# A two-layer graph and expert kernel on eight cores: the first group's x1 in two banks, norms signalled block by block, and new places for the steps

## Chip, cores and metric
One Trainium2 chip, all 8 cores, one launch. The 64 graphs are split over the cores, 8 each, and the cores exchange nothing. The metric is the device time of the slowest core in microseconds.

## What is computed
x is (64, 128, 128) and adj (64, 128, 128), all float32. Two layers follow one another, each a graph step and an expert step on layer-normalised input, each with a residual.

```python
# layer 0, on xn = layernorm(x); the graph step adds to x
h  = (1 + eps) * xn + adj @ xn
x1 = x + relu(h @ W1 + b1) @ W2 + b2
# experts 0: scores of 8, the two best unweighted, on layernorm(x1)
x2 = x1 + sum_e mask[e] * (gelu(n @ W1[e] + b1[e]) @ W2[e] + b2[e])
# layer 1 graph: five fixed groups of 25 tokens, normalised adjacency, two convolutions, fused
x3 = x2 + sum_g softmax(fusion_w)[g] * graph_conv2(layernorm(x2))
# experts 1: softmax, two best, weights renormalised, plus the tokens themselves
out = x3 + n + sum_e combine[e] * (gelu(n @ w1[e] + b1[e]) @ w2[e] + b2[e])
```
The surrounding function that chains the four parts is left out here; the residuals and norms above are those of the kernel. eps, W1, b1, W2 and b2 differ from part to part.

## The kernel before
Each core has 8 blocks of 128 tokens by 128 features, taken in four groups of two (`SIZE`, `GROUPS`). Per group the front runs: statistics of x_in and their power -0.5 on GpSimd (`norm_stats`, `rstd_pow`), normed blocks (`norm_apply`), (1 + eps) times the identity added to adj (`adj_eye`), agg0 on TensorE, its copy on ScalarE, two hidden halves (`hid0`), x1 (`x1_mm`: a bias matmul of two rows, ones times the high and low part of b2, then eight matmuls), the residual addition (`x1_add`), statistics and norm again, and transposes (`xt_mm`) whose result is split into a high part in fp32r (`xt_hi`, ScalarE) and a rest (`xt_lo`, VectorE). Weights of the expert steps arrive in pieces of 512 columns and are split in the same way (`split`: w_hi on ScalarE, w_lo on VectorE).

The expert part is a list of 56 steps, `STEPS`: 32 of layer 0 (four groups by eight experts, each with two hidden chunks), 16 of layer 1 on packs of three blocks, 8 on the packed rest. Step i issues `z_mm` (three matmuls a chunk: high by high, low by high, high by low) into one of two z banks, ScalarE makes the gelu, `y_mm` follows two steps later (`LAG`) into one of three y banks, and VectorE accumulates three loop turns later (`acc`), scaled by the pick's weights. A z bank is free after its gelu, a y bank after its accumulation. b2 of the experts comes in by `rows`, `b2mix` and `b2add`, which need b2_diag in two parts (ScalarE's `b2_high` at L408, VectorE's `b2_rest`); the profile calls the tiles b_diag and b_part.

All other work is put beside the expert steps by hand-fixed tables, one for each engine: `PE_PLACES`, `ACT_PLACES`, `DVE_PLACES`, `POOL_PLACES`. An entry (step, n, i, part) is issued on its engine behind quarter `part` of loop turn i; -1 is before the loop. Every engine runs its entries in order, so an entry that waits holds all behind it. SyncE issues the loads in a fixed order: x_in and adj of group 0, g0_w1, group 1, g0_w2, group 2, weight pieces 0, 6, 1, group 3, 7, 2, 8, b2_diag, and then the rest. Fillers (`warm`, `keep_warm`) are matmuls on zeros with no reader, to keep TensorE busy while it waits.

Lines that the text uses: L353 and L354 loads of x_in and adj; L408 ScalarE's copies; L417 gelu; L430 hidden layer; L517 power; L582 accumulation; L625, L628, L630 statistics; L636 normed blocks; L646 adj_eye; L652 to L654 the parts of the bias row; L664 x1 addition; L671 xt_lo; L788 w_lo; L850, L851, L854 z; L876 y; L889 agg0; L896 hid0; L908 bias of x1; L915 x1; L928 transposes; L1033 fillers.

## Time and profile before

| what | value |
|---|---|
| median of 3 runs | 123.07 us (122.88 to 123.18) |
| the profiled execution's own time | 123.78 us |
| its span, slowest core (3) | 122.0 us |
| spans of the cores | 120.6 to 122.0 us |
| TensorE busy | 115.7 us, 95% |
| VectorE busy | 93.5 us, 77% |
| ScalarE busy | 59.7 us, 49% |
| GpSimd busy | 18.7 us, 15% |
| moved by DMA | 7.68 MB |

Each core has a span of its own, from its first to its last instruction; the time is that of the slowest with what lies around it. Starts are us from a core's span start, so the same operation can be compared between cores. Busy times of matmuls are modelled at their ends, so neighbours overlap. "[1.23 <-ACT hid L417]" is idle time of the engine ahead of a row and what ended it.

### The profile page before, as it was taken

What the parts mean: (1) busy time and instruction counts of PE and PEld (TensorE: products, weight loads), DVE (VectorE), ACT (ScalarE), POOL (GpSimd) and SP (SyncE); (2) the same over time, 40 slices, a digit from 0 to 9 for tenths busy, and PEclk for the clock granted to TensorE, in tenths of its full rate; (3) what the DMA queues carried; (4) which work ended last, traced back from release to release, by engine and by line L of the source; (5) the groups of instructions that cost most, each with busy time, mean ns of one, the idle gap of its engine ahead of it and who ended that gap; (6) DMA issues with size and microseconds to landing.
All of it is one profiled execution on the core that took longest, in us unless ns stands there. A gap on an engine that the chain in (4) does not pass through costs nothing.

```text
span 122.0 us, 2668 instructions; the slowest of 8 cores (120.6 to 122.0 us)
## 1 busy us (share of the span) xinstructions
PE 115.7 (95%) x896; PEld 108.8 (89%) x896; DVE 93.5 (77%) x385; ACT 59.7 (49%) x132; POOL 18.7 (15%) x32
## 2 busy tenths in 40 slices
PE   6989995999999999999999999999999999999981
PEld 4667895899999989999999999999899999999970
DVE  0775987689777856969954648999979879998892
ACT  4233457937486553565554845654560251354530
POOL 4322200081230000202000005101330200312000
PEclk9999999999999999999999999999999999999999
DMA  4689999930000000000000000000000000100201
GB/s 107 169 253 285 284 267 418 307 143 2 0 8 0 8 17 0 5 0 11 0 5 0 0 13 13 0 5 7 4 0 8 0 0 10 55 0 0 68 5 43
DMA packets 4953, 7.68 MB, mean 63 GB/s; under 512 B 596, under 2 KB 3052, under 8 KB 4812
## 3 DMA queue, kind: packets, MB, share of 16 engines
q1 hardware_dynamic: 4792, 7.42, 20.1%
q8 instruction: 7, 0.11, 0.4%
q10 hardware_dynamic: 148, 0.10, 0.3%
q14 instruction: 6, 0.05, 0.2%
HBM read 6.79 MB, written 0.52 MB: 60 GB/s over the span
## 4 chain that ended last, share of the span: by engine, by line
PE 73%; DMA 8%; DVE 6%; SPq 6%; issue 2%; ACT 1%; DVEq 0%
PE y L876 32%; PE z L850 9%; DMA b_diag<-in_b_diag 8%; PE z L854 8%; PE z L851 8%; DVE out_r L582 2%; SPq L357 2%; PE pa L999 2%; SPq L354 2%; DVE out_c L582 2%; SPq L353 1%; PE pb L990 1%; PE pa L990 1%; PE pa L915 1%; PE pb L915 1%
## 5 line engine op out<-in xcount | busy, mean ns | idle before, releaser
L417 ACT ACTIVATE hid<-z,tiny 128x256 f32<-128x256 f32 (+1 forms) x88 | 42.8, 492 | 33.6 <-PE z L854 33.3
L876 PE MATMUL y<-stage,hid 128*128 128x128 f32 x384 | 58.4, 276 | 0.5 <-DVE out_c L582 0.3
L876 PEld LDWEIGHTS y<-stage,hid 128*128 128x128 f32 x384 | 51.5, 191 | 1.8 <-issue 1.1
L850 PE MATMUL z<-xt_hi,w_hi 128*128 128x256 f32 (+1 forms) x88 | 33.0, 375 | 1.2 <-ACT hid L417 1.2
L854 PE MATMUL z<-xt_lo,w_hi 128*128 128x256 f32 (+1 forms) x88 | 25.8, 293 | 0.0
L851 PE MATMUL z<-xt_hi,w_lo 128*128 128x256 f32 (+1 forms) x88 | 25.7, 292 | 0.0
L517 POOL TENSOR_TENSOR rstd<-var_eps,pow_half 128x2 f32<-128x2 f32 (+2 forms) x13 | 9.9, 763 | 77.1 <-DVE var_eps L630 77.1
L582 DVE SCALAR_TENSOR_TENSOR x<-y,weights,x 128x128 f32<-128x128 f32 x58 | 17.8, 345 | 3.3 <-PE y L876 2.3
L850 PEld LDWEIGHTS z<-xt_hi,w_hi 128*128 128x128 f32 x88 | 16.9, 192 | 1.7 <-issue 1.4
L851 PEld LDWEIGHTS z<-xt_hi,w_lo 128*128 128x128 f32 x88 | 16.9, 192 | 0.0
L854 PEld LDWEIGHTS z<-xt_lo,w_hi 128*128 128x128 f32 x88 | 16.6, 189 | 0.0
L582 DVE SCALAR_TENSOR_TENSOR out_r<-y,weights,out_r 128x128 f32<-128x128 f32 x48 | 13.7, 343 | 0.3
L1033 PE MATMUL y<-warm 128*128 128x256 bf16 x46 | 8.4, 350 | 1.1 <-DVE warm L820 1.1
L1033 PEld LDWEIGHTS y<-warm 128*128 128x128 bf16 x46 | 5.5, 124 | 2.7 <-DVE warm L820 1.1
L582 DVE SCALAR_TENSOR_TENSOR out_c<-y,weights,out_c 128x128 f32<-128x128 f32 x16 | 4.4, 345 | 0.3 <-PE y L876 0.2
L788 DVE TENSOR_TENSOR w_lo<-stage,w_hi 128x512 fp32r<-128x512 f32 x6 | 4.1, 685 | 0.0
L671 DVE TENSOR_TENSOR xt_lo<-pc,xt_hi 128x384 fp32r<-128x384 f32 (+1 forms) x3 | 1.5, 510 | 3.2 <-ACT xt_hi L408 3.2
L408 ACT ACTIVATE w_hi<-stage 128x512 fp32r<-128x512 f32 x6 | 3.7, 623 | 0.0
L529 POOL TENSOR_TENSOR power<-pow_base,exponent 128x3 f32<-128x3 f32 (+1 forms) x3 | 2.4, 812 | 8.0 <-DVE exponent L693 8.0
L625 DVE BATCH_NORM_STATS2 stats<-x_in 128x6 f32<-128x128 f32 x8 | 1.9, 278 | 2.2 <-DMA x_in<-in_x 2.2
L628 DVE BATCH_NORM_AGGREGATE mean_var<-stats 128x2 f32<-128x6 f32 x26 | 3.2, 166 | 0.5
L636 DVE TENSOR_SCALAR normed<-x_in,mean_var,rstd 128x128 f32<-128x128 f32 x8 | 2.4, 344 | 1.2 <-POOL rstd L517 1.2
(187 smaller groups left out, 144.4 us busy)
## 6 DMA issues: line engine op xcount, KB each, us to landing
stage<-in_e_w SPq DMA_DIRECT2D x12, 256.0 KB, 9.0
late_in<-in_late SPq DMA_DIRECT2D x1, 1408.0 KB, 13.4
x_in<-in_x SPq DMA_DIRECT2D x4, 128.0 KB, 4.3
adj<-in_adj SPq DMA_DIRECT2D x4, 128.0 KB, 5.2
b_diag<-in_b_diag SPq DMA_DIRECT2D x1, 384.0 KB, 10.1
out_rest<-out_r SPq DMA_DIRECT2D x2, 192.0 KB, 2.3
g_w<-in_g_w SPq DMA_DIRECT2D x2, 128.0 KB, 4.4
block<-in_block SPq DMA_DIRECT2D x1, 256.0 KB, 9.9
```

Source lines behind the costliest of these rows:

```text
L354: sp.dma_start(flat(adj[:, gs(n), :]), a["adj"][n]).then_inc(adj_loaded[n], 16)
L408: return nc.scalar.activation(dst, src, ACT.Copy)
L417: nc.scalar.activation(hid[:, q % HID_RING, 0:w], z[q % Z_RING][:, 0:w], ACT.Gelu, bias=bias)\
L517: nc.gpsimd.tensor_tensor(rstd[k][:, at], var_eps[k][:, at], pow_half[:, 0:at.stop - at.start], ALU.pow)\
L582: return V.scalar_tensor_tensor(out=to, in0=y_bank(i, part)[rows, j * P:(j + 1) * P], scalar=weights[kind][rows, n, 0, j, e:e + 1], in1=sr ...
L628: V.bn_aggr(mean_var[k][:, b, :], stats[k][:, b, :]).then_inc(ln[k]["moments"], 1)
L788: V.tensor_tensor(w_lo[:, at], stage[:, i, :], w_hi[:, at].bitcast(F32), ALU.subtract)\
L850: mm(dst, w_hi[:, cols], xt_hi[kind][:, span], start=True, stop=False)
L851: mm(dst, w_lo[:, cols], xt_hi[kind][:, span], start=False, stop=False)
L854: mm(dst, w_hi[:, cols], xt_lo[kind][:, span], start=False, stop=True).then_inc(s["z_ready"], 1)
L876: last = mm(y_bank(i, part)[:, j * P:(j + 1) * P], hid[:, q % HID_RING, j * P:(j + 1) * P], stage[:, piece, at:at + P], start=(c == 0), st ...
L1033: mm(y[1][:, 0:2 * P], warm[:, 0:P], warm[:, :], start=True, stop=True)
```

## The change
1. x1 of group 0 goes to two banks, y[0] and y[2], one block each. Its bias matmuls become a step of their own, `bias`, ahead of agg0 of group 1. Each block signals for itself, and VectorE adds the two blocks one by one and waits block by block in the statistics.
2. `norm_apply` signals each block. agg0 and the transposes wait for each block; GpSimd's residual waits for its last one.
3. The bias row takes one VectorE operation, sign times its high part plus a second row set (0, b2) that the host lays out, in place of three. `b2_row_lo` goes; the input g0_b2 is twice as large, and `tiny` has one more column.
4. The fillers, 46 as before, are cut up and placed anew: 14 and then pairs. Those of k = 6 wait for the first power; before, the group of four with k = 2 did.
5. The four tables are new. Among the moves: `b2` on ScalarE from behind (0, 3) to (3, 0); `eye` 2 on VectorE from (1, 0) to (0, 0), ahead of `stats0` 2 and `x1` 0; `gate` to before the loop; `split` 0 on ScalarE behind `hid0` 1; `hid0` 2 on TensorE from (1, 1) to (0, 2); `stats0` 3, `stats1` 1 ahead of `score0` 0; `b2mix0` 0 from (2, 3) to (4, 3).

The diff, with the tables cut to their beginnings:

```diff
-WARM = (14, 10, 4) + (2,) * 9
+WARM = (14,) + (2,) * 16
...
-    ("warm", 0, -1, 0), ("warm", 1, -1, 0), ("agg0", 0, -1, 0), ("warm", 2, -1, 0), ("hid0", 0, -1, 0),
-    ("hid0_end", 0, -1, 0), ("agg0", 1, -1, 0), ("x1", 0, -1, 0), ("hid0", 1, -1, 0), ("warm", 3, -1, 0),
-    ("warm", 4, -1, 0), ("warm", 5, -1, 0), ("warm", 6, -1, 0), ("warm", 7, -1, 0), ("warm", 8, -1, 0),
-    ("x1", 1, -1, 0), ("xt0", 0, -1, 0), ("warm", 9, -1, 0), ("warm", 10, -1, 0), ("agg0", 2, -1, 0),
-    ("score0", 0, 0, 3), ("warm", 11, 0, 3), ("hid0", 2, 1, 1), ("rows0", 0, 2, 1), ("b2mix0", 0, 2, 3),
...
+    ("warm", 0, -1, 0), ("warm", 1, -1, 0), ("warm", 2, -1, 0), ("warm", 3, -1, 0), ("warm", 4, -1, 0),
+    ("agg0", 0, -1, 0), ("warm", 5, -1, 0), ("warm", 6, -1, 0), ("warm", 7, -1, 0), ("hid0", 0, -1, 0),
+    ("hid0_end", 0, -1, 0), ("bias", 0, -1, 0), ("warm", 8, -1, 0), ("agg0", 1, -1, 0), ("x1", 0, -1, 0),
+    ("hid0", 1, -1, 0), ("warm", 9, -1, 0), ("warm", 10, -1, 0), ("warm", 11, -1, 0), ("warm", 12, -1, 0),
+    ("warm", 13, -1, 0), ("x1", 1, -1, 0), ("xt0", 0, -1, 0), ("agg0", 2, -1, 0), ("warm", 14, -1, 0),
+    ("warm", 15, -1, 0), ("hid0", 2, 0, 2), ("score0", 0, 1, 2), ("warm", 16, 1, 3), ("xt0", 1, 3, 2),
+    ("rows0", 0, 3, 2), ("b2mix0", 0, 4, 3), ("x1", 2, 5, 0), ("score0", 1, 5, 2), ("agg0", 3, 7, 1),
...
-    ("agg0", 0, -1, 0), ("hid0", 0, -1, 0), ("hid0_end", 0, -1, 0), ("agg0", 1, -1, 0), ("split", 0, -1, 0),
-    ("hid0", 1, -1, 0), ("split", 1, -1, 0), ("xt0", 0, -1, 0), ("agg0", 2, -1, 0), ("b2", 0, 0, 3),
-    ("rows0", 0, 2, 0), ("split", 2, 2, 2), ("hid0", 2, 2, 3), ("split", 3, 4, 2), ("agg0", 3, 6, 1),
...
+    ("agg0", 0, -1, 0), ("hid0", 0, -1, 0), ("hid0_end", 0, -1, 0), ("agg0", 1, -1, 0), ("hid0", 1, -1, 0),
+    ("split", 0, -1, 0), ("xt0", 0, -1, 0), ("split", 1, -1, 0), ("agg0", 2, -1, 0), ("hid0", 2, 1, 2),
+    ("split", 2, 2, 1), ("b2", 0, 3, 0), ("rows0", 0, 4, 0), ("xt0", 1, 4, 2), ("split", 3, 5, 0), ("agg0", 3, 8, 0),
...
-    ("stats0", 0, -1, 0), ("eye", 0, -1, 0), ("norm0", 0, -1, 0), ("bias", 0, -1, 0), ("stats0", 1, -1, 0),
-    ("eye", 1, 0, 1), ("norm0", 1, 0, 1), ("stats0", 2, 0, 2), ("x1", 0, 0, 2), ("stats1", 0, 0, 2),
-    ("norm0", 2, 0, 2), ("eye", 2, 1, 0), ("norm1", 0, 1, 0), ("gate", 0, 1, 0), ("split", 0, 1, 0), ("xt0", 0, 1, 1),
-    ("split", 1, 1, 2), ("eye", 3, 1, 3), ("x1", 1, 2, 0), ("score0", 0, 2, 0), ("b2", 0, 2, 0), ("fuse_w", 0, 2, 2),
-    ("b2add0", 0, 2, 2), ("stats1", 1, 3, 0), ("split", 2, 3, 1), ("norm1", 1, 3, 2), ("stats0", 3, 3, 3),
-    ("x1", 2, 3, 3), ("split", 3, 5, 0), ("norm0", 3, 5, 1), ("stats1", 2, 5, 2), ("norm1", 2, 6, 2),
-    ("xt0", 1, 7, 1), ("block", 0, 7, 2), ("score0", 1, 9, 3), ("xt0", 2, 9, 3), ("score0", 2, 12, 1),
...
+    ("stats0", 0, -1, 0), ("eye", 0, -1, 0), ("gate", 0, -1, 0), ("norm0", 0, -1, 0), ("stats0", 1, -1, 0),
+    ("bias", 0, -1, 0), ("eye", 1, -1, 0), ("norm0", 1, -1, 0), ("eye", 2, 0, 0), ("stats0", 2, 0, 1),
+    ("x1", 0, 0, 2), ("stats1", 0, 0, 3), ("norm1", 0, 1, 0), ("norm0", 2, 1, 2), ("split", 0, 1, 2),
+    ("xt0", 0, 1, 3), ("x1", 1, 1, 3), ("stats0", 3, 2, 0), ("split", 1, 2, 0), ("stats1", 1, 2, 1),
+    ("score0", 0, 2, 3), ("norm1", 1, 2, 3), ("split", 2, 3, 0), ("b2", 0, 3, 1), ("b2add0", 0, 3, 2),
+    ("xt0", 1, 4, 2), ("split", 3, 5, 0), ("eye", 3, 5, 2), ("x1", 2, 5, 2), ("norm0", 3, 5, 2), ("fuse_w", 0, 6, 0),
+    ("stats1", 2, 6, 0), ("norm1", 2, 7, 0), ("block", 0, 7, 1), ("score0", 1, 7, 3), ("xt0", 2, 7, 3),
...
+    ("norm2", 1, 37, 1), ("norm3", 1, 37, 3), ("xt1", 1, 38, 2), ("hid1", 0, 39, 0), ("hid1", 1, 39, 0),
+    ("score1", 1, 39, 1), ("rows1", 1, 39, 2), ("b2add1", 1, 40, 3), ("conv", 0, 41, 2), ("x3c", 0, 43, 2),
+    ("stats4", 0, 43, 2), ("norm4", 0, 45, 1), ("xt2", 0, 46, 2), ("score2", 0, 47, 2), ("rows2", 0, 49, 2),
+    ("b2add2", 0, 51, 3),
 ]
...
+        def x1_ps(b):
+            if b < SIZE:
+                return (y[0], y[2])[b][:, 0:P]
+            return bank[0][b // SIZE][:, b % SIZE * P:(b % SIZE + 1) * P]
...
                 if n >= 2:
-                    act.wait_ge(s["x1_ps"], n - 1)
+                    act.wait_ge(s["x1_ps"], n - 2 + SIZE)
                 act.wait_ge(s["hid0_ps"], n * HALVES + (HALVES if n else c + 1))
...
-                pool.wait_ge(ln[norm]["normed"], n + 1)
+                pool.wait_ge(ln[norm]["normed"], at.stop)
...
-                if k == 1:
-                    dve.wait_ge(s["x1_done"], n + 1)
+                if k == 1 and n:
+                    dve.wait_ge(s["x1_done"], n + SIZE)
...
+                    if k == 1 and n == 0:
+                        dve.wait_ge(s["x1_done"], b + 1)
                     V.bn_stats(stats[k][:, b, :], src[:, b, :]).then_inc(ln[k]["moments"], 1)
...
-                    last = V.tensor_scalar(normed[k][:, b, :], src[:, b, :], mean_var[k][:, b, 0:1],
-                                           rstd[k][:, b:b + 1], ALU.subtract, ALU.mult)
-                last.then_inc(ln[k]["normed"], 1)
+                    V.tensor_scalar(normed[k][:, b, :], src[:, b, :], mean_var[k][:, b, 0:1], rstd[k][:, b:b + 1],
+                                    ALU.subtract, ALU.mult).then_inc(ln[k]["normed"], 1)
...
-                link = chain(dve, s["b2_row_step"], 0)
-                link(V.tensor_tensor(b2_row_lo[:, :], g0_b2[:, :], b2_row_hi[:, :].bitcast(F32), ALU.subtract))
-                link(V.tensor_scalar(b2_row_lo[:, :], b2_row_lo[:, :], ident[0:2, 1:2], None, ALU.mult))
-                V.scalar_tensor_tensor(out=b2_row[:, :], in0=b2_row_hi[:, :].bitcast(F32), scalar=ident[0:2, 0:1],
-                                       in1=b2_row_lo[:, :], op0=ALU.mult, op1=ALU.add).then_inc(s["b2_row_step"], 1)
+                V.scalar_tensor_tensor(out=b2_row[:, :], in0=b2_row_hi[:, :].bitcast(F32), scalar=sign[0:2, 0:1],
+                                       in1=g0_b2[:, 1, :], op0=ALU.mult, op1=ALU.add).then_inc(s["b2_row_done"], 1)
...
             def x1_add(n):
-                dve.wait_ge(s["x1_ps"], n + 1)
+                if n == 0:
+                    for b in range(SIZE):
+                        dve.wait_ge(s["x1_ps"], b + 1)
+                        V.tensor_tensor(x1[:, b, :], x1_ps(b), x_in[:, b, :], ALU.add).then_inc(s["x1_done"], 1)
+                    return
+                dve.wait_ge(s["x1_ps"], n + SIZE)
...
             def agg0(n):
-                pe.wait_ge(ln[0]["normed"], n + 1)
                 pe.wait_ge(s["adj_done"], n + 1)
                 if n == 2:
                     pe.wait_ge(s["hid0_done"], HALVES)
                 if n == 3:
                     pe.wait_ge(ex[0]["b2_done"], 1)
                 for k, b in enumerate(range(n * SIZE, (n + 1) * SIZE)):
+                    pe.wait_ge(ln[0]["normed"], b + 1)
                     last = mm(bank[0][n][:, k * P:(k + 1) * P], normed[0][:, b, :], adj[:, b, :], start=True, stop=True)
                 last.then_inc(s["agg0_ps"], 1)
...
+            def x1_bias(_):
+                pe.wait_ge(s["ones_r_set"], 1)
+                pe.wait_ge(s["b2_row_done"], 1)
+                for b in range(SIZE):
+                    mm(x1_ps(b), ones_r[:, :], b2_row[:, :], start=True, stop=False)
+
             def x1_mm(n):
-                if n == 0:
-                    pe.wait_ge(s["ones_r_set"], 1)
-                    pe.wait_ge(s["b2_row_step"], 3)
-                pe.wait_ge(s["hid0_done"], n * HALVES + (HALVES if n else 1))
-                mm(bank[0][n][:, 0:GROUP_COLS].rearrange("p (b d) -> p b d", b=SIZE), ones_r[:, :], wide(b2_row[:, :], 1, SIZE),
-                   start=True, stop=False)
                 pe.wait_ge(s["hid0_done"], n * HALVES + HALVES)
+                if n:
+                    mm(bank[0][n][:, 0:GROUP_COLS].rearrange("p (b d) -> p b d", b=SIZE), ones_r[:, :],
+                       wide(b2_row[:, :], 1, SIZE), start=True, stop=False)
                 if n == 0:
                     pe.wait_ge(s["w2_loaded"], 16)
                 for k in range(SIZE):
                     for c in range(HALVES):
-                        last = mm(bank[0][n][:, k * P:(k + 1) * P], hid0_t[:, n % 2, c, k * P:(k + 1) * P], g0_w2[:, c, :],
-                                  start=False, stop=(k == SIZE - 1 and c == HALVES - 1))
-                last.then_inc(s["x1_ps"], 1)
+                        last = mm(x1_ps(n * SIZE + k), hid0_t[:, n % 2, c, k * P:(k + 1) * P], g0_w2[:, c, :], start=False,
+                                  stop=(c == HALVES - 1 and (n == 0 or k == SIZE - 1)))
+                    if n == 0 or k == SIZE - 1:
+                        last.then_inc(s["x1_ps"], 1)
 
             def xt_mm(k, n):
                 norm = (1, 3, 4)[k]
-                pe.wait_ge(ln[norm]["normed"], n + 1)
                 for j in range(BLOCKS[k][n]):
+                    pe.wait_ge(ln[norm]["normed"], groups[k][n].start + j + 1)
                     last = nc.tensor.transpose(bank[k][n][:, j * P:(j + 1) * P], normed[norm][:, groups[k][n].start + j, :],
...
-                if k == 2:
+                if k == 6:
                     pe.wait_ge(ln[0]["rstd"], 1)
...
+            "sign": np.where(np.arange(P) == 0, 1, -1).astype(np.float32).reshape(P, 1),
+    g0_b2 = np.broadcast_to(v["L0_gnn_b2"], (2, 2, P)).copy()
+    g0_b2[0, 1] = 0
```

## Rows read from the trace of the kernel before

**Rows 1.** The cores: span and mean granted TensorE clock of each core.
```profile
core 0: 120.7 us, clock 1.000
...
core 3: 122.0 us, clock 1.000
...
core 5: 121.4 us, clock 1.000
```

**Rows 2.** The chain of waits, core 3: start us, us, engine, what, count.
```profile
23.16 0.44 PE y L876 x4
```

**Rows 3.** The windows, core 3: stretch, length, busy time (count) of each engine, clock.
```profile
18.00:21.00 3.00, 1.77 (x12) 1.51 (x11) 2.21 (x9) 1.80 (x4) 0.00 (x0) 1.00 1.13 421
...
24.00:115.00 91.00, 90.82 (x736) 88.30 (x735) 73.96 (x309) 46.44 (x102) 13.92 (x17) 1.00 0.04 12
```

**Rows 4.** The timeline, core 3: start us, us, instruction [idle before, releaser].
```profile
1.05 4.82 PEld L1033 LDWEIGHTS y<-warm 128*128 128x128 bf16 x24 [1.05 <-DVE warm L820]
...
18.79 1.06 ACT L408 ACTIVATE b_part<-b_diag 96x1024 fp32r<-96x1024 f32 x1 [1.31 <-DMA b_diag<-in_b_diag]
...
19.75 0.81 ACT L417 ACTIVATE hid<-z,tiny 128x256 f32<-128x256 f32 x2
...
20.35 0.36 PE L850 MATMUL z<-xt_hi,w_hi 128*128 128x256 f32 x1 [1.23 <-ACT hid L417]
```

**Rows 5.** The timeline, core 5, TensorE at the same place.
```profile
19.85 0.36 PE L850 MATMUL z<-xt_hi,w_hi 128*128 128x256 f32 x1 [0.28 <-ACT hid L417]
```

**Rows 6.** The timeline, core 0, ScalarE at the same place.
```profile
17.50 1.05 ACT L408 ACTIVATE b_part<-b_diag 96x1024 fp32r<-96x1024 f32 x1
```

**Rows 7.** The timeline, core 5, the front up to the first expert matmul.
```profile
5.83 0.60 DVE L636 TENSOR_SCALAR normed<-x_in,mean_var,rstd 128x128 f32<-128x128 f32 x2 [0.60 <-POOL rstd L517]
...
6.97 0.34 DVE L654 SCALAR_TENSOR_TENSOR b_row<-b_row_hi,tiny,b_row_lo 2x128 fp32r<-2x128 f32 x1
...
7.24 0.47 DVE L625 BATCH_NORM_STATS2 stats<-x_in 128x6 f32<-128x128 f32 x2
...
9.17 0.60 DVE L636 TENSOR_SCALAR normed<-x_in,mean_var,rstd 128x128 f32<-128x128 f32 x2 [0.60 <-POOL rstd L517]
...
9.83 0.71 PE L889 MATMUL pc<-adj,normed 128*128 128x128 f32 x4 [1.02 <-DVE normed L636]
...
10.47 0.38 PE L908 MATMUL pa<-b_row,ones_r 2*128 2x256 f32 x1
...
10.78 1.16 PE L915 MATMUL pa<-g_w,hid_t 128*128 128x128 f32 x8
...
11.97 0.42 DVE L664 TENSOR_TENSOR x<-pa,x_in 128x256 f32<-128x256 f32 x1 [1.32 <-PE pa L915]
...
12.64 1.47 PE L1033 MATMUL y<-warm 128*128 128x256 bf16 x12
12.84 0.84 ACT L430 ACTIVATE hid_t<-pc,tiny 128x256 f32<-128x256 f32 x2 [1.36 <-PE pc L896]
...
14.04 0.38 PE L908 MATMUL pc<-b_row,ones_r 2*128 2x256 f32 x1
...
14.85 0.69 DVE L788 TENSOR_TENSOR w_lo<-stage,w_hi 128x512 fp32r<-128x512 f32 x1
...
15.35 0.38 PE L928 MATMUL pa<-tiny,normed 128*128 128x128 f32 x2
...
16.37 0.36 PE L850 MATMUL z<-xt_hi,w_hi 128*128 128x256 f32 x1
```

**Rows 8.** The transfer of x_in of group 1, core 5: issue, us to landing.
```profile
L353 SPq DMA_DIRECT2D x_in<-in_x x1: 429/429/429, 2.1 to 2.1; - x1
...
DMA to landing us min/median/max: 5.0/5.0/5.0
```

**Rows 9.** The transfer of adj of group 2, core 3: issue, us to landing.
```profile
L354 SPq DMA_DIRECT2D adj<-in_adj x1: 437/437/437, 4.0 to 4.0; - x1
...
DMA to landing us min/median/max: 5.4/5.4/5.4
```

More of the change, by code:

```diff
@@ L500, in _ @@
             act.wait_ge(s["b2_row_loaded"], 16)
-            copy(b2_row_hi[:, :], g0_b2[:, :]).then_inc(s["b2_row_hi"], 1)
+            copy(b2_row_hi[:, :], g0_b2[:, 0, :]).then_inc(s["b2_row_hi"], 1)
             run_beside(steps, ACT_BESIDE, -1, 0)
@@ L1035, in _ @@
             steps = {"warm": keep_warm,
-                     "agg0": agg0, "hid0": hid0, "hid0_end": lambda n: hid0_half(n, 1), "x1": x1_mm,
+                     "agg0": agg0, "hid0": hid0, "hid0_end": lambda n: hid0_half(n, 1), "bias": x1_bias, "x1": x1_mm,
                      "xt0": lambda n: xt_mm(0, n), "xt1": lambda n: xt_mm(1, n), "xt2": lambda n: xt_mm(2, n),
```

18 lines of the change are left out of this document (8 added, 10 removed), and 39 rows, old and new, of tables (ACT_PLACES, DVE_PLACES, PE_PLACES, POOL_PLACES).

## The prediction, made before the changed kernel was run

> **What bounds the kernel now.** I read the spans of all cores first [rows 1]. They run from 120.6 to 122.0 us at a granted clock of 1.00, so the slowest, core 3, is an outlier of 1.3 us over core 0, and the number that is timed is its span. The profiled execution took 123.78 us, 1.8 more than that span, and stands 0.71 over the median of 123.07; my sum is made against 123.78. The chain of work that ended last is mostly TensorE's, in pieces such as four y matmuls in 0.44 us, 0.11 each [rows 2]. The table of windows says where it is not full: from 24 to 115 us TensorE is busy 90.82 of 91.00 us, while from 18 to 21 us it is busy 1.77 of 3.00 [rows 3]. So behind 24 us the kernel is a queue of matmuls with nothing to win but the matmuls themselves, and every microsecond won before the first expert matmul, or in the hole at 18 to 21 us, should come out at the end, one for one, unless a later wait eats it.
>
> The timeline shows the hole on core 3 [rows 4]: ScalarE has the copy of b2_diag (b_part) behind the second gelu, its transfer lands only at 18.79, the copy takes 1.06, and the gelus queued behind it start at 19.75; TensorE, which needs one for its next z bank, sat idle 1.23 us until 20.35. Core 5 shows 0.28 of the same wait [rows 5], core 0 none, its copy running at 17.50 [rows 6]. This is nearly the whole difference between cores 3 and 0.
>
> The front is read on core 5, which will be the slowest once the hole is gone [rows 7]: normed blocks of group 0 at 5.83, the bias operations to 7.31, statistics of group 1 at 7.24, its normed blocks from 9.17 to 9.77, agg0 at 9.83, bias matmul 10.47, x1 from 10.78, its addition at 11.97, hidden layer of group 1 on ScalarE 12.84 to 13.68, x1 of group 1 at 14.04, the transposes at 15.35, first expert matmul at 16.37.
>
> **The change part by part.** *Copy of b2_diag later.* It moves from behind gelu (0,1) to behind gelu (3,0), with rows0 and b2mix0 of group 0 behind it, and b2add0 from before the first accumulation to behind it. From the first expert matmul, at 15.4 with the earlier front below, to gelu (3,0) stand 21 z and 8 y matmuls at 0.11 [rows 2], 3.2 us; hid0 of group 2, the scores and two fillers put between them, an estimated 1.2; and the gelu, 0.4 (two take 0.81 [rows 4]): it ends at about 20.3. The latest landing, 18.79, is then covered by 1.5 us. The copy still costs ScalarE 1.06 us in line, as on core 0, where no hole comes of it. Gain: 1.23 us on core 3, 0.28 on core 5, 0 on core 0.
>
> *Bias parts by one operation, and later.* Two of three small VectorE operations go (7.31 less 6.43 is 0.88 for three; one is 0.34, so 0.54 goes), and the one that stays moves behind the statistics of group 1, where VectorE would wait for GpSimd's power anyway (0.60 idle before 9.17). The statistics of group 1 could start 0.81 earlier, at 6.43. But on core 5 its x_in lands at 2.12 + 5.0 = 7.1 [rows 8], so 0.1 is all that core gets. The gate operation, 0.17 long in the same kind of gap before 5.83, is free.
>
> *Normed blocks signalled singly.* The first block of a pair is ready 0.30 before the second (two in 0.60). TensorE needs 0.22 to issue one block's two matmuls, so agg0 of group 1 has only one block left when the second arrives: about 0.25 off. Group 0 wins as much, but x1 of group 0 does not wait for it: its hidden layer was ready ahead of agg0 of group 1.
>
> *Bias matmul early, two banks.* It ran between agg0 and x1, 10.47 to 10.78: 0.31 off the path; two narrower ones are now issued before agg0 of group 1, where TensorE sat idle 1.02 us. With a bank per block the addition of block 0 runs under the matmuls of block 1. Two additions of 128 columns cost more than one of 256 (0.42); I take 0.28 to 0.35 each from the normed blocks' 0.30, so 0.56 to 0.70 together, of which the first is hidden; x1 is whole 0.1 earlier. That arm is not the last one in TensorE's order, since x1 of group 1 precedes the transposes.
>
> *Fillers and hidden layer of group 1.* x1 of group 1 started 0.36 after its hidden layer was ready (14.04 against 13.68), behind twelve filler matmuls of 0.12 each. Ten now stand there: 0.24 off. Split 0 on ScalarE moves behind that layer; its row has TensorE as the releaser of the layer, so nothing is won there.
>
> Sum for core 5: 0.1 + 0.25 + 0.31 + 0.24 = 0.9 us, with the ends 0.53 if the single signals give nothing and the fillers half, 1.2 if the statistics get 0.3 more. The first expert matmul comes at 15.4 to 15.5. What is late next is VectorE: its new order is norm1, norm0 of group 2 (0.60), then split 0 (0.69 [rows 7]), which I place at 15.2. That ties within 0.2.
>
> *A new wait.* adj_eye of group 2 moves from after the third norm to directly behind norm0 of group 1, at about 8.8 to 9.7. Its data lands at 4.01 + 5.4 = 9.4 on core 3 [rows 9]. VectorE then waits up to 0.6 on that core, and queued behind it are the statistics of group 2, the x1 addition, norm1, split 0 and xt_lo. On core 3 the front gains therefore about 1.0 and not 1.3; on core 5 nothing is lost, as VectorE arrives there after the data.
>
> *The other orders* (some sixty places on four engines). Nothing is added, and fillers stay 46. The trace of before has no row for the new orders. Below, they could win the 0.18 us of idle that 24 to 115 has; above, one in-order wait like that of rows 4 would cost 1.23. The nearest row is the window 24:115, where the same steps sit in much the same slots; walking the first six steps by row durations I find waits of 0.1 and 0.2. I take 0.1 and keep the ends for the range. The last steps on VectorE keep their order relative to the accumulations, except rows2, one step earlier and not awaited.
>
> So core 5: 121.4 - 0.28 - 0.9 = 120.2. Core 3: 122.0 - 1.23 - 1.0 = 119.8. Slowest 120.2, with 0.1 for the orders 120.3, and 1.8 around it: 122.1; the cores' landings differ from run to run, so I round to 122.0. Against the median this is 1.1 us, 0.9%; the typical run before looks like core 5 rather than core 3 (121.4 + 1.8 is 123.2), so of the 1.23 most runs get only a part.
>
> **The rivals.** *A, the front is floored by landings (0.14).* If x_in and adj of group 1 land on some core later than on core 5, the statistics gain nothing and only the copy's wait goes. For: landings here range widely already [rows 8, 9]. Against: the bias matmul and the fillers do not hang on them. Core 5 less 0.28 and less 0.31 gives 122.6, less 0.28 alone 122.9.
>
> *B, the copy still waits, so that the change does not do what it says (0.03).* It would need a landing after 20.3, 1.5 later than any row. The gain on core 3 shrinks by what is over: 122.8 at 1 us over.
>
> *C, the clock (0.06).* Granted clock reads 1.000, yet the first 24 fillers on core 3 took 4.82 us of weight loading, 0.20 each [rows 4], and twelve later ones 0.12 each [rows 7], near the two levels of 1.2 and 2.4 GHz. TensorE had been idle before the slow ones and busy before the fast ones. Eight fillers, not ten, now stand between the landing of x_in and agg0. If the rise came after agg0 and hid0 of group 0, their some 0.44 and 0.8 us of matmul would be up to half slower again: 0.5 us, 122.5. The Trainium skill (TensorE: Matmul & The Clock Gate, Part 1) says the throttled state is the default and activity releases it; by that rule less filling speaks against this change, and the rows agree that the early matmuls are slow.
>
> *D, orders give back the gain (0.06).* If VectorE at the start, which now does statistics of groups 3 and 1 ahead of the first pick, makes TensorE wait about 1 us for split 2 or the first accumulation: 123.0, no change. I walk the pick's end at 20.0 and its reader on TensorE at 20.9.
>
> *E, slower (0.07).* adj_eye of group 2 blocks VectorE. Before, it ran some 4 us after its data and could not. Each microsecond of landing past 9.7 comes through one for one. To lose the 1.0 of front gain it needs landing at 10.7, and from there the kernel is slower on a core that had no hole; at 11.2, 0.5 us: 123.6. Latest in the rows: 9.4.
>
> **How the numbers follow.** The forecast as told has 0.64, with 121.5 to 122.5; the rivals have the chances beside their names. Within 0.3% (122.70 to 123.44, about what a measurement of this kernel can tell from no change) fall the upper half of A, B and D, together 0.16; slower is E, 0.07; faster are the forecast, the lower half of A, and C, 0.77. The range runs from 121.4 (the statistics' 0.3 and the 0.18 won, and luck in the slowest core) to 123.0 (A's upper end and D).
>
> **What would show it.** Right: no idle of TensorE over 0.3 us at the first z of step 3 on any core; the copy of b2_diag without a DMA releaser; bias matmuls ahead of agg0 of group 1; first expert matmul near 15.4 on the latest core; 24 to 115 us as full as before. Wrong: VectorE waiting for adj right before the third use of L646; a wait of TensorE for w_lo or an accumulation between 18 and 28 us; early matmuls of agg0 at 0.4 us each; the first expert matmul at 16 or later on the slowest core.

## The result, and the profile after

The changed kernel took 122.12 us (median of 6 runs, 121.91 the lowest); beside it the kernel before took 123.12 us (122.81 to 123.31). The ratio is 0.9926, with a 95% interval of 0.9901 to 0.9951: faster by 0.7%, and outside the 0.3% that the prediction counted as no change. The forecast was 122.0, faster. Executions in which cores show a lower granted clock take longer, and where times are compared below this is without them; here that leaves out the run of 137.74 us. The profiled execution took 122.61 us, 1.81 over its slowest span, against 123.78 and 1.8 before: 1.17 us less where the sum had 1.78.

The cores of the changed kernel, span and mean granted clock; they answer to [rows 1]:

```profile
core 0: 119.3 us, clock 1.000
...
core 3: 120.8 us, clock 1.000
...
core 5: 119.6 us, clock 1.000
...
core 7: 119.1 us, clock 1.000
```

Core 5 fell from 121.4 to 119.6, where 120.2 was forecast, and core 3 from 122.0 to 120.8, where 119.8 was. Core 5 gained 1.8 where 1.2 was said, and the slowest core 1.2 where 2.2 was.

One number sorts this. Call *z* the start of the first expert matmul and *rest* the span less z. The rest was 104.66 us on core 0 before (120.72 less 16.06), 105.07 on core 5 and 106.08 on core 3. In the changed kernel it is 104.74 to 104.87 on all eight cores (spans are printed to 0.1, so a rest is good to 0.05): the holes of [rows 4, 5] are gone. All that now separates the cores is z: 14.31 on core 7, 14.81 on core 5, 15.93 on core 3. On core 3 z has not moved at all (15.92 before).

The timeline of core 3 in the changed kernel: start us, us, instruction [idle before, releaser]. It answers to [rows 4] and, step by step, to [rows 7]:

```profile
7.44 0.49 DVE L633 BATCH_NORM_STATS2 stats<-x_in 128x6 f32<-128x128 f32 x2 [1.57 <-DMA x_in<-in_x]
...
8.32 0.34 DVE L658 SCALAR_TENSOR_TENSOR b_row<-b_row_hi,tiny,g_b 2x128 fp32r<-2x128 f32 x1
8.49 1.12 POOL L523 TENSOR_TENSOR rstd<-var_eps,pow_half 128x2 f32<-128x2 f32 x1 [3.26 <-DVE var_eps L638]
8.59 0.47 DVE L653 SCALAR_TENSOR_TENSOR adj<-tiny,eps_col,adj 128x256 f32<-128x256 f32 x1
...
8.80 0.40 PE L916 MATMUL y<-b_row,ones_r 2*128 2x128 f32 x2 [0.63 <-DVE b_row L658]
...
9.65 0.60 DVE L644 TENSOR_SCALAR normed<-x_in,mean_var,rstd 128x128 f32<-128x128 f32 x2 [0.60 <-POOL rstd L523]
...
10.14 0.68 PE L898 MATMUL pc<-adj,normed 128*128 128x128 f32 x4 [0.61 <-DVE normed L644]
10.17 0.48 DVE L653 SCALAR_TENSOR_TENSOR adj<-tiny,eps_col,adj 128x256 f32<-128x256 f32 x1
...
10.66 1.06 PE L927 MATMUL y<-g_w,hid_t 128*128 128x128 f32 x8
...
11.55 1.03 PE L905 MATMUL pc<-agg_t,g_w 128*128 128x256 f32 x4
...
12.62 0.84 ACT L436 ACTIVATE hid_t<-pc,tiny 128x256 f32<-128x256 f32 x2 [1.38 <-PE pc L905]
...
13.61 0.38 PE L921 MATMUL pc<-b_row,ones_r 2*128 2x256 f32 x1
...
15.93 0.36 PE L859 MATMUL z<-xt_hi,w_hi 128*128 128x256 f32 x1
...
21.52 1.05 ACT L414 ACTIVATE b_part<-b_diag 96x1024 fp32r<-96x1024 f32 x1
```

What to see: VectorE waits 1.57 us for x_in of group 1, which on this core landed at 7.4 (issued at 2.1, 5.3 to landing). From there everything follows at fixed distances. The bias matmuls stand ahead of agg0 of group 1; the copy of b2_diag, now at 21.52, waits for nothing (18.79 with 1.31 of waiting in [rows 4]); adj_eye of group 2 (10.17) has no wait for its data on this core. On core 5 x_in was there when VectorE came, and the statistics started at 6.32:

```profile
6.32 0.49 DVE L633 BATCH_NORM_STATS2 stats<-x_in 128x6 f32<-128x128 f32 x2
...
14.81 0.36 PE L859 MATMUL z<-xt_hi,w_hi 128*128 128x256 f32 x1
```

Both cores need 8.49 us from the statistics of group 1 to z, and four more cores 8.49 or 8.50; core 7 needs 8.40 and core 2 8.80. Before it was 9.13 on every core (core 5: 7.24 to 16.37 [rows 7]). So the front is two terms: when the statistics start, which is the later of landing and VectorE's queue, and the distance behind them, 0.64 shorter. On core 2 a third comes in, the matmuls of group 0, as shown below.

The windows of core 3 (stretch, length, busy us and count of PE, PEld, DVE, ACT, POOL, granted clock, DMA share, GB/s), to set beside [rows 3]:

```profile
18.00:21.00 3.00, 3.00 (x29) 2.99 (x28) 2.63 (x18) 2.78 (x7) 1.36 (x2) 1.00 1.13 410
24.00:115.00 91.00, 90.03 (x727) 87.36 (x725) 74.41 (x305) 45.99 (x101) 12.10 (x15) 1.00 0.04 15
```

The hole at 18 to 21 us is full. But 24 to 115 us is less full than before, 90.03 against 90.82, because of two new idles, which every core has:

```profile
87.09 0.91 PE L885 MATMUL y<-stage,hid 128*128 128x128 f32 x6 [0.62 <-ACT hid L423]
...
107.42 0.28 PE L953 MATMUL pb<-gate_part,xt_hi 128*128 128x16 f32 x1 [0.32 <-DVE xt_lo L680]
```

### The profile page after: what moved, and what is told of

It is laid out like the page before. It is cut to its first block, busy times and chain, and to the rows that moved or that the text cites. A ratio compares the mean times of both kernels' runs of the same rounds, so it can differ in the third digit from the quotient of the medians.

```text
span 120.8 us, 2669 instructions; the slowest of 8 cores (119.1 to 120.8 us)
## 1 busy us (share of the span) xinstructions
PE 114.7 (95%) x897; PEld 108.4 (90%) x897; DVE 93.8 (78%) x384; ACT 59.7 (49%) x132; POOL 18.5 (15%) x32
## 3 DMA queue, kind: packets, MB, share of 16 engines
HBM read 6.79 MB, written 0.52 MB: 61 GB/s over the span
## 4 chain that ended last, share of the span: by engine, by line
PE 83%; DVE 7%; DMA 4%; issue 1%; SPq 1%; POOL 1%; ACT 0%; DVEq 0%
PE y L885 33%; PE z L859 10%; PE z L863 9%; PE z L860 9%; DMA x_in<-in_x 4%; DVE out_r L588 3%; PE pa L1012 2%; PE y L1046 1%; PE pb L1003 1%; PE pa L1003 1%; POOL rstd L523 1%; PE pa L927 1%; PE pb L927 1%; PE pc L927 1%; DVE stats L633 1%
## 5 line engine op out<-in xcount | busy, mean ns | idle before, releaser
L644 DVE TENSOR_SCALAR normed<-x,mean_var,rstd 128x128 f32<-128x128 f32 x8 | 2.4, 343 | 1.1 <-POOL rstd L523 1.1
```

The lines of the kernel that those rows point to most:

```text
L644: V.tensor_scalar(normed[k][:, b, :], src[:, b, :], mean_var[k][:, b, 0:1], rstd[k][:, b:b + 1], ALU.subtract, ALU.mult).then_inc(ln[k]["n ...
```

## The experiments

Below, z and rest are as above, "distance" is from the start of the statistics of group 1 to z, and "before" or "changed" is the kernel that was edited. A ratio is against the kernel before as it ran beside that version, and that kernel took 123.12 us beside the changed one but 123.5 (median) beside the copy moved late or early, the one bank and the pair signals. So ratios of different groups of runs do not order versions half a per cent apart; distance, rest and spans do.

**The copy of b2_diag and what follows from it, moved late (before).** The rest of the change stays out.

```diff
-ACT ("b2", 0, 0, 3), ("rows0", 0, 2, 0)        PE ("rows0", 0, 2, 1), ("b2mix0", 0, 2, 3)
+ACT ("b2", 0, 3, 0), ("rows0", 0, 4, 0)        PE ("rows0", 0, 3, 2), ("b2mix0", 0, 4, 3)
-DVE ("b2", 0, 2, 0), ("b2add0", 0, 2, 2)
+DVE ("b2", 0, 3, 1), ("b2add0", 0, 3, 2)
```

> The kernel before with one move: the copy of b2_diag on ScalarE from behind gelu (0,1) to behind gelu (3,0), with rows0, b2mix0 and b2add0 of group 0 and the VectorE part at the places of the changed kernel. I read two numbers on every core: the start of the first expert matmul, and the rest, which is the span less that start. Before, the rest was 104.66 on core 0 and 106.08 on core 3. Theory (the copy's wait is worth its hole, and the later places cost nothing): starts stay near 15.9 to 16.4, the rest is 104.5 to 104.8 on all eight cores, no idle of TensorE at 18 to 21 us, slowest span about 121.1, ratio 0.993 to 0.998. Rival (the copy's wait was one core's bad luck and the whole gain is the front's): rests spread below 105 already, ratio 1.000. Rival D (the later b2add0 makes an accumulation late): rest 105.5 or more on every core.

Measured: 124.21 and 124.22 us with every core at a granted clock of 0.996 or more, and 125.74 with core 5 at 0.985; ratio 1.0110 (1.0028 to 1.0192), slower. These expectations, 0.993 to 0.998, fell. The same kernel ran again for its rows:

> The kernel before with only the copy of b2_diag and its followers at the late places, once more, for a profile at the full clock. Its timed runs had all eight spans at 121.9 to 122.4, so 1.3 us are added on every core behind the front, and the theory that the late places cost nothing in the old order has fallen. New theory: VectorE reaches b2add0 of group 0 in front of work that TensorE needs and waits there for b2mix0; I expect one idle stretch of TensorE of 1.0 to 1.6 us between 20 and 32 us on every core, ended by VectorE or by a gelu that waits for an accumulation, and rest 106.0 to 106.4. Rival: the time is lost later than 32 us, or in many small pieces.

Measured: 124.23 us, and 126.19 with core 4 at a granted clock of 0.984. In this last one, which has the rows, z is 15.92 to 16.34 and rest 106.01 to 106.14 on the other seven cores, and TensorE has one idle stretch of 1.26 to 1.28 us near 29 us on each of them: the second set of expectations held. The timeline of core 0:

```profile
23.64 1.22 DVE L872 TENSOR_TENSOR b_part<-b_diag,b_part 32x1024 fp32r<-32x1024 f32 x1 [0.79 <-ACT b_part L546]
...
26.13 0.42 DVE L744 TENSOR_TENSOR x<-pa,x 128x256 f32<-128x256 f32 x1 [0.38 <-PE pa L1093]
...
27.80 0.86 DVE L720 SCALAR_TENSOR_TENSOR x<-y,weights,x 128x128 f32<-128x128 f32 x3
28.58 0.68 DVE L926 TENSOR_TENSOR w_lo<-stage,w_hi 128x512 fp32r<-128x512 f32 x1
...
29.32 0.39 PE L988 MATMUL z<-xt_hi,w_hi 128*128 128x256 f32 x1 [1.27 <-DVE w_lo L926]
```

VectorE's own part of b2_diag, 1.22 us, ran at 19.44 in the kernel before (core 0). Now it stands at 23.64, behind 0.79 of waiting for ScalarE's copy; the addition of the b2 mix waits 0.38 for TensorE at 26.13; behind it stand statistics, an addition and the accumulations, then w_lo of the next weights, at 28.58 where it was 26.75, and TensorE idles 1.27 us for that. The wait for the copy is gone and 1.3 us are lost ten microseconds later, on every core and not on one. This is the mechanism of rival D, in the order of before. The changed kernel has this copy and no such idle: w_lo comes at 24.90 on its core 0, ahead of the addition and the statistics that it stood behind. So part of the "other orders", which the prediction priced at a cost of 0.1 and no gain, probably makes the late copy free; the VectorE order alone was not tried.

**The copy alone, back early (changed).**

```diff
-ACT ("split", 2, 2, 1), ("b2", 0, 3, 0)
+ACT ("b2", 0, 0, 3), ("split", 2, 2, 1)
```

> The changed kernel with its copy of b2_diag back behind gelu (0,1) on ScalarE, nothing else. Theory: the front is 1.1 to 1.6 us earlier now and the transfer is not, so ScalarE reaches the copy at about 16.4 and waits for a landing at 17.5 to 18.7: holes of TensorE of 0.8 to 2.2 us on all eight cores, rest 105.6 to 107 in place of 104.8, and most of the gain gone: ratio 0.997 to 1.005. So the two parts are worth more together than apart. Rival (the parts simply add): the holes are those of before, 0 to 1.2 us, ratio 0.995.

Measured: 123.21 to 123.73 us in the five executions with every core at a granted clock of 0.995 or more, slowest spans 121.4 to 121.9; ratio 1.0036 (0.9996 to 1.0077); distance 8.49 or 8.50 on seven cores, rest 105.47 to 106.29. Core 3, timeline:

```profile
18.00 1.06 ACT L443 ACTIVATE b_part<-b_diag 96x1024 fp32r<-96x1024 f32 x1 [1.01 <-DMA b_diag<-in_b_diag]
...
19.56 0.36 PE L888 MATMUL z<-xt_hi,w_hi 128*128 128x256 f32 x1 [0.93 <-ACT hid L452]
```

The hole is 0.5 to 1.2 us on all eight cores, where before the change core 0 had none [rows 6]: an earlier front runs into the same landing. Without the copy's move the whole front gain is given back; with it the slowest spans are 120.1 to 120.8 in place of 121.4 to 121.9. Beside the new front the move is worth some 1.2 us of the slowest core, and on every core something, where the prediction had 1.23 on one, 0.28 on another and 0 on a third.

**One bank for x1 of group 0, bias matmul late, one addition (changed).**

```diff
-("bias", 0, -1, 0),
 def x1_mm(n):
+    mm(bank[0][n] ..., ones_r, wide(b2_row, 1, SIZE), start=True, stop=False)   # for n == 0 too
     for k, c: mm(bank[0][n][:, k * P:(k + 1) * P], ...)
```

> The changed kernel with x1 of group 0 as before: one bank, its bias matmul between agg0 of group 1 and x1, one addition of 256 columns, one signal. Theory: the bias matmul's 0.31 comes back on TensorE's path: first expert matmul 0.3 us later than in the changed kernel at the same landing of x_in of group 1 (15.1 where x_in is early, landing plus 8.8 where it is late), rest 104.8 unchanged, ratio 0.995. Rival (it was hidden): start as in the changed kernel, 0.9926. Rival (two banks let the additions run earlier and that arm decides): 0.5 or more later.

Measured: 122.66 us (122.61 without the one run of 124.52), ratio 0.9921 (0.9880 to 0.9962), rest 104.74 to 104.96, distance 8.99 on all cores: 0.50 longer. TensorE on core 2:

```profile
9.96 0.68 PE L891 MATMUL pc<-adj,normed 128*128 128x128 f32 x4 [1.49 <-DVE normed L642]
10.57 0.38 PE L910 MATMUL pa<-b_row,ones_r 2*128 2x256 f32 x1
10.88 1.16 PE L917 MATMUL pa<-g_w,hid_t 128*128 128x128 f32 x8
...
11.87 1.03 PE L898 MATMUL pc<-agg_t,g_w 128*128 128x256 f32 x4
```

x1 starts 0.92 after agg0; in the changed kernel 0.52 (10.14 to 10.66 on core 3). So 0.40 of the 0.50 lies at this spot: the bias matmul's own 0.31, and 0.09 by which agg0 holds it longer than it holds x1. The last 0.10 is x1 itself: from its start to the hidden layer of group 1 are 0.99 here (10.88 to 11.87) and 0.89 in the changed kernel (10.66 to 11.55 on core 3). All 0.50 are thus TensorE's own time; the additions on VectorE are not in it. The ratio, 0.9921, looks no worse than the changed kernel's 0.9926; the time, 0.5 us longer, and the distance show the loss.

**Normed blocks signalled in pairs (changed).**

```diff
-    V.tensor_scalar(normed[k][:, b, :], ...).then_inc(ln[k]["normed"], 1)
+    last = V.tensor_scalar(normed[k][:, b, :], ...)
+last.then_inc(ln[k]["normed"], 1)
```

> The changed kernel with one signal for a pair of normed blocks, as before. Theory: agg0 of group 1 starts 0.25 to 0.3 later and its last block is no longer ahead, first expert matmul 0.25 later where the landing of x_in of group 1 decides and up to 0.5 where it does not (group 0's agg0 then counts too), rest 104.8, ratio 0.995 to 0.997. Rival (TensorE's own queue covers it): start unchanged.

Measured: 122.34 us, ratio 0.9916 (0.9884 to 0.9949); distance 8.68 or 8.69 on all cores: 0.19 longer than the changed kernel's 8.49, where 0.25 was expected.

**The bias operation ahead of the statistics of group 1 (changed).**

```diff
-("stats0", 1, -1, 0), ("bias", 0, -1, 0),
+("bias", 0, -1, 0), ("stats0", 1, -1, 0),
```

> The changed kernel with the one bias operation back ahead of the statistics of group 1. Theory: the start of the front is the landing of x_in of group 1; on cores where it lands after about 7.0 the operation (0.33) is free and the first z stays at landing plus 8.5; only on cores where it lands before that does z come later, by up to 0.34. The slowest core does not change, spans 119.1 to 120.8. Rival, as the change's removal of work reads: VectorE's queue sets the front, then all cores start z 0.34 later, landing plus 8.8.

Measured once: 122.55 us. Both sets of expectations fell. Cores 4 to 7 had a granted clock of 0.987 to 0.993 here, so rest is read on cores 0 to 3, where it is 104.77 to 104.82. The distance is not 8.49 and not 8.8 but 8.23 to 8.25 on seven cores. Core 3, timeline:

```profile
6.10 0.33 DVE L719 SCALAR_TENSOR_TENSOR b_row<-b_row_hi,tiny,g_b 2x128 fp32r<-2x128 f32 x1
6.76 0.49 DVE L694 BATCH_NORM_STATS2 stats<-x_in 128x6 f32<-128x128 f32 x2 [0.33 <-DMA x_in<-in_x]
...
7.64 0.48 DVE L714 SCALAR_TENSOR_TENSOR adj<-tiny,eps_col,adj 128x256 f32<-128x256 f32 x1
...
7.81 0.87 POOL L584 TENSOR_TENSOR rstd<-var_eps,pow_half 128x2 f32<-128x2 f32 x1 [2.26 <-DVE var_eps L699]
```

GpSimd's power for group 1 takes 0.86 to 0.88 here on seven cores with adj_eye alone beside it, as in the kernel before (0.86 to 0.87 on all cores); 1.12 on six of eight cores of the changed kernel, where the bias operation and adj_eye both run beside it; and 0.70 with neither (the same operation for group 2, at 10.67). So the place "in VectorE's wait for GpSimd", which looked free, lengthens that very wait by 0.25 on most cores. What counts is when VectorE's operation ends: in the kernel before it ends 0.31 after the power has started for group 1 and 0.42 after for group 0, and the powers take 0.86 and 0.99; in the changed kernel, 0.56 after, 1.12. That is 0.55 to 0.57 behind the operation each time. On cores 2 and 7 of the changed kernel adj_eye started later, 0.30 and 0.18 us into the power, and the power took 0.73 and 0.72. The Trainium skill (SBUF — State Buffer, SBUF: two separate sides) says that a VectorE operation with two SBUF inputs and a GpSimd operation that reads SBUF take a shared port in turn, whole instruction by whole instruction; by that rule the two operations, both of two inputs, hold the power back, and the durations agree with it in direction, with 0.72 and 0.73 where the power came ahead of adj_eye. Which comes first is a matter of some hundredths: on core 2 of the version with adj_eye back, below, the starts are those of the slow case and the power took 0.73.

The eighth core shows rival E. Core 1, timeline:

```profile
10.31 0.48 DVE L714 SCALAR_TENSOR_TENSOR adj<-tiny,eps_col,adj 128x256 f32<-128x256 f32 x1 [1.33 <-DMA adj<-in_adj]
```

adj of group 2 took 6.3 us to land there (4.04 + 6.3 = 10.3), VectorE stood 1.33 us in front of it, and the distance was 9.04 in place of 8.24: 0.8 lost. Among the four cores at full clock this one had the longest span, 120.4.

**adj_eye of group 2 back behind the statistics of x1 (changed).**

```diff
-("eye", 2, 0, 0),
-("norm1", 0, 1, 0),
+("eye", 2, 1, 0), ("norm1", 0, 1, 0),
```

> The changed kernel with adj_eye of group 2 back behind the statistics of x1 and ahead of norm1 of group 0. Theory (it blocks only when adj of group 2 lands late, and then VectorE has slack): first expert matmul at the landing of x_in of group 1 plus 8.5, as in the changed kernel, within 0.1. Rival E (it blocks): starts are 0.3 to 0.6 earlier on cores with late adj of group 2. Rest 104.8 either way.

Measured once: 122.1 us, spans 119.3 to 120.3, rest 104.74 to 104.83, distance 8.49 to 8.51 on six cores, as with the early place. On cores 2 and 4 it was 8.33 and 8.09, with a power of 0.73 in place of 1.12. On core 3 adj of group 2 landed at 9.5 (4.0 and 5.5), later than the early place would have come there (statistics at 5.96 and the 2.73 of core 3 of the changed kernel, 8.7); the distance was 8.51. The early place with the same timing is core 3 of the version with the late orders as before: statistics at 5.97, VectorE 0.52 us in front of adj, distance 8.66, 0.15 to 0.2 lost. In the changed kernel's own record core 2 waits 0.40 us there and core 7 0.27, and neither loses by it: from agg0 of group 1 to z are 5.72 us on both, as on cores without such a wait (5.72 to 5.79). So rival E's wait occurs, and a short one is mostly covered. Core 2's distance of 8.80 has another source, the matmuls of its group 0 (timeline of core 2):

```profile
6.17 0.98 PE L898 MATMUL pa<-adj,normed 128*128 128x128 f32 x4 [0.23 <-DVE normed L644]
...
9.28 0.61 PE L898 MATMUL pc<-adj,normed 128*128 128x128 f32 x4
```

agg0 of group 0 took 0.98 there and 0.68 on six other cores, and agg0 of group 1 follows without idle time of TensorE, though its normed blocks were ready from 8.3 on (8.00 and 0.30).

**Two more fillers ahead of x1 of group 1 (changed).**

```diff
-WARM = (14,) + (2,) * 16        ("warm", 13, -1, 0), ("x1", 1, -1, 0),
+WARM = (14,) + (2,) * 17        ("warm", 13, -1, 0), ("warm", 17, -1, 0), ("x1", 1, -1, 0),
```

> The changed kernel with twelve in place of ten filler matmuls ahead of x1 of group 1. Theory of the prediction: each of them stands on the path, 0.12 apiece, so z comes at landing plus 8.7 to 8.75 where it was plus 8.5, rest 104.8 as before, spans 0.24 longer. Rival: the two additional ones fill a wait for the hidden layer (x1 of group 1 started only 0.14 after it in the changed kernel, and 0.1 of that is hand-over), so z comes 0.1 later or less.

Measured once: 123.26 us, with the longest spans on cores at a granted clock of 0.986 and 0.992, so the time is not compared; distance 8.71 to 8.72 on six of eight cores: 0.22 longer, rest on cores 0 to 3 104.77 to 104.87. The prediction's price, and not the rival's.

**The late orders as before (changed).** All places from step 35 on, and GpSimd's statistics of the second layer, as in the kernel before:

```diff
-POOL ("stats2", 1, -1, 0), ("stats3", 1, -1, 0)   DVE ("b2add1", 0, 35, 3), ("stats3", 1, 36, 1), ...
+POOL ("stats3", 1, -1, 0), ("stats2", 1, -1, 0)   DVE ("stats3", 1, 35, 0), ("b2add1", 0, 35, 2), ...
```

> The changed kernel with every step from loop turn 35 on at the places of the kernel before, and GpSimd's last two statistics in the old order. The changed kernel has two idle stretches of TensorE on every core, 0.6 at 85.9 (a y waits) and 0.3 near 106, where the kernel before had none. Theory M (they are new waits of the late places and cost what they last): both go, rest 104.8 falls to 103.9 to 104.2, ratio 0.985. Rival (the end is set by VectorE's queue of accumulations, whose idle is only moved): the idle of TensorE comes back in the last ten microseconds, rest 104.6 to 104.9, ratio 0.992.

Measured: 122.53 us, ratio 0.9891 (0.9821 to 0.9962), rest 105.07 to 105.16. Both sets of expectations fell, as rest is 0.3 longer and neither shorter nor the same. The idles of 0.6 and 0.3 are gone and another has come, core 3:

```profile
85.67 0.46 PE L1029 MATMUL y<-stage,hid 128*128 128x128 f32 x2 [0.57 <-DVE out_r L732]
```

With only steps 35 to 42 as before:

> The changed kernel with the places of its steps 35 to 42 as before the change, later ones as changed. With all places from 35 on as before, rest was 105.1 (0.3 more than 104.8), the idles of 0.6 at 86 us and 0.3 at 106 were gone and one of 0.6 for an accumulation had come. Theory: the 0.3 lies in the steps 35 to 42, where GpSimd's and VectorE's statistics of the second layer are queued: rest 105.1 again. Rival: it lies in the last steps, around the third layer; then rest is 104.5 to 104.8 and TensorE's idles before 90 us are gone.

Measured: rest 104.95 to 105.04 on cores 0 to 3 (cores 4 to 7 ran at a granted clock of 0.985 to 0.987, so no time is compared), with the idle of 0.6 for out_r in place of the one for a gelu, and with the 0.3 for xt_lo still there. The theory's place is right and its size too large. So the new late orders are worth some 0.3 us in an equally early front, about 0.2 of it in steps 35 to 42: near 86 us about 0.6 us of TensorE's time is lost in either order, and the order only chooses what it waits for.

**x_in of group 1 issued first (changed).**

```diff
+sp.dma_start(flat(x_in[:, gs(1), :]), a["x"][1]).then_inc(x_loaded[1], 16)
 (the first weights of the layer)
-load_group(1)
+sp.dma_start(flat(adj[:, gs(1), :]), a["adj"][1]).then_inc(adj_loaded[1], 16)
```

> The changed kernel with x_in of group 1 issued ahead of g0_w1 and adj of group 1 behind it: x_in of group 1 goes 0.47 us earlier. Theory (its landing is the floor of the front: first expert matmul is landing plus 8.5 on cores 1 and 3 of the changed kernel, at 14.3 to 14.9 on cores where it is early): the landing comes 0.3 to 0.5 earlier, no core starts later than 15.4, slowest span 120.0 to 120.3 in place of 120.8, ratio 0.988 to 0.991. Rival (adj or g0_w1 is the next floor, or the landing depends on what all transfers share): starts as in the changed kernel, ratio 0.9926.

Measured: 121.59 us (121.53 to 121.82), ratio 0.9826 (0.9770 to 0.9883). The transfer is issued at 1.64 in place of 2.12 and still takes 3.8 to 5.0 us. Cores, span and clock:

```profile
core 0: 120.0 us, clock 1.000
...
core 6: 119.1 us, clock 1.000
core 7: 119.9 us, clock 1.000
```

The fastest core is where it was (119.1), the slowest 0.8 lower (120.8 in the changed kernel), which is what was forecast of the landing as the floor. Over its four timed executions the slowest core took 119.7 to 120.0, over the five of the changed kernel 120.1 to 120.8, so by the spans this version is ahead of both kernels, by some 0.5 us. Its ratio is better than the 0.988 to 0.991 expected, but part of that is the kernel before, which took 123.15 to 124.66 beside it: the version with the late orders as before, 0.3 longer behind z than the changed kernel, has 0.9891 in the same group of runs. On core 1 the next floor shows: VectorE waits 0.68 for adj of group 1, which now goes later, and the distance is 8.88. Whether the bias operation ahead of the statistics adds its 0.25 to it was not tried.

**The same with the transposes ahead of x1 of group 1.**

```diff
-("x1", 1, -1, 0), ("xt0", 0, -1, 0), ("agg0", 2, -1, 0),
+("xt0", 0, -1, 0), ("x1", 1, -1, 0), ("agg0", 2, -1, 0),
```

> The x_first kernel with the transposes of group 0 (xt0 0) ahead of x1 of group 1 on TensorE. In x_first the second normed block of x was ready at 13.59, the transposes started at 14.16, behind bias and x1 of group 1 (12.86 to 14.33): 0.57 of waiting in line. Theory: that line is on the path of the early cores; transposes start when the normed blocks are there, z starts 0.3 to 0.6 earlier (landing of x_in plus 7.6 to 7.9 where it was plus 8.1), x1 of group 1 ends 0.7 later, and nothing waits for that, as its addition stands behind xt_lo on VectorE: slowest span 119.5 to 119.8, ratio 0.979 to 0.984. Rival: the expert matmuls start earlier, but the split of the weights (w_lo 14.02 to 14.70 on VectorE, w_hi 14.86 on ScalarE) or x1 of group 1 is next, and the first z come with holes: z earlier by 0.3, rest longer by as much, ratio 0.982 to 0.987. Slower would need the addition of group 1 to be late for the statistics of group 1, by more than 1 us.

Measured: 123.52 us (median of 12; cores 4 to 7 below a granted clock of 1.00 in all of them, and the kernel before beside it too), ratio 0.9945 (0.9908 to 0.9981). Theory and rival fell: z did not come 0.3 to 0.6 earlier but 0.8 later, at a distance of 9.33 on three cores and 9.43 to 10.00 on the rest, with rest unchanged (104.68 to 104.79 on cores 0 to 3). On four of those five VectorE also stood 0.41 to 0.73 in front of adj of group 2, the wait of rival E. TensorE on core 0:

```profile
13.10 0.58 PE L942 MATMUL pa<-tiny,normed 128*128 128x128 f32 x2 [0.46 <-DVE normed L645]
...
13.61 0.38 PE L922 MATMUL pc<-b_row,ones_r 2*128 2x256 f32 x1
...
15.72 0.36 PE L860 MATMUL z<-xt_hi,w_hi 128*128 128x256 f32 x1
```

TensorE now idles 0.46 for the first normed block and more for the second (two transposes in 0.58, 0.38 in the changed kernel), time that x1 of group 1 had covered, and x1 of group 1 and agg0 of group 2 are still ahead of z in its order. The wait of the transposes that was read as time in line was not a wait of the engine: in the changed kernel TensorE has no gap between the hidden layer of group 1 and z, and its own work is the path.

## Why the prediction came out as it did

**The copy.** Right: no DMA releaser at the copy, no hole at 18 to 21 us, rest equal on all cores. Mis-sized in what it is worth: read only against the kernel before, it was 1.23 on core 3 and 0.28 on core 5; beside the earlier front it is 0.5 to 1.2 on every core. And "no hole comes of it", as on core 0, did not hold for the later place by itself: in the old order it costs 1.3 us on every core.

**The four front terms.** The step that failed is the start of the statistics of group 1, which the prediction set by the landings of one record: 0.1 earlier on core 5, from its 5.0 us to landing, and on core 3 a front gain of 1.3, less 0.3 for rival E's wait. The 1.3 is not worked out; the three other terms are 0.80, so some 0.5 of it must be the statistics. The same transfer takes 3.6 to 5.3 us over the records. Core 5 had 4.2 this time and its statistics came 0.92 earlier (7.24 to 6.32). Core 3 had 5.3 after 3.7 before, they came 0.65 later (6.79 to 7.44), and its front gained 0.0 where 1.0 was forecast; the 0.3 for E did not occur on it. So z was 15.93 on the slowest core where "near 15.4" was to show the forecast right and 16 or later wrong. The other terms, forecast and as the distance shows them:

| term | forecast | measured by undoing it |
|---|---|---|
| bias matmul early, two banks | 0.31, and 0.1 off the path | 0.50 |
| single signals | 0.25 | 0.19 |
| two fillers fewer | 0.24 | 0.22 |
| bias operation behind the statistics | 0 behind them | -0.25 |
| sum | 0.80 | 0.66 |
| distance, 9.13 to 8.49 | | 0.64 |

The sum closes to 0.02. The prediction named GpSimd's power as the cover for the bias operation and did not ask whether cover and covered share something; undoing that place gains 0.25. The first term was 0.19 too low: besides the bias matmul's 0.31, x1 starts 0.09 sooner behind agg0 and takes 0.10 less of TensorE in two banks, where the prediction looked for a gain of 0.1 in the additions. That these two errors nearly cancel is luck.

**The other orders.** A net cost of 0.1 was forecast; rest is 104.74 to 104.87 against 104.66 on core 0 before, so the size was right and the reasons were not. The sign "24 to 115 us as full as before" missed, with 90.03 for 90.82. There are idles of 0.6 and 0.3 that the walk through the first six steps could not see; from 110 us to the end TensorE is less idle (10.80 less 7.93 is 2.87 us; before, 10.70 less 7.51 is 3.19), as the last window shows, of core 3 of the changed kernel:

```profile
110.00:120.80 10.80, 7.93 (x65) 7.30 (x63) 8.16 (x32) 3.69 (x9) 0.00 (x0) 1.00 0.10 31
```

and of core 0 of the kernel before:

```profile
110.00:120.70 10.70, 7.51 (x60) 6.74 (x58) 7.86 (x30) 3.48 (x8) 0.00 (x0) 1.00 0.11 33
```

Some matmul records are missing in each trace, so the balance can't be closed finer. That the orders win nothing is wrong: the late copy costs 1.3 us in the old order and nothing in the new one, and the late places save 0.3 in the new front.

**The rivals.** A, the floor by landings, happened to the slowest core of the profiled execution: its front gained nothing, only the hole went (122.0 less 1.23 is 120.8), and that execution's 122.61 is what A's lower end was priced at. In the other four the slowest span was 120.1 to 120.3, the forecast's, and they set the median. B did not occur: the copy on core 3 comes 2.7 us later than in [rows 4]. C showed on one core and not on the deciding one: agg0 of group 0, the first after fewer fillers, took 0.98 us on core 2, 0.81 on core 3 and 0.68 on the other six (before: 0.98 on core 3, 0.69 to 0.71 on the rest), and that of group 1 0.68 on core 3 (0.71 in [rows 7]), at a granted clock of 1.00 in the windows. Before, TensorE was idle 0.64 us ahead of agg0 of group 1 on the core with 0.98 and nothing was lost; now core 2 has no idle time there and a distance of 8.80. D is real in the old order with the late copy, and absent from the changed kernel. E is real on single cores: in the records of the kernels with the early place VectorE waits 0.17 to 0.73 us for adj of group 2 on none to four of the eight cores, and 1.33 on one. The waits of 0.40 and 0.27 in the changed kernel meet the sign that was to show the prediction wrong, yet cost nothing; the 1.33 cost 0.8, and none was on the core that decided the changed kernel's time.

**The time.** From 123.78 the sum came to 122.0, from slowest spans of 120.2 or 120.3. The profiled one is 120.8, 0.6 higher, by the late landing on core 3; the other four give 120.1 to 120.3. So the forecast of 1.1 us against the median met 1.0 us. The distance and the hole are shown; that the time came so close is in part luck, as the start on the slowest core, the bias operation and the two banks were each off by about 0.2 us or more, in both directions.
